# Delta-rule decoder block: spikes compared on GpSimd during the scan, first pair's spike term added by matmul, a new order of work, and one layer norm folded into the next

**Profile.** The page is one execution under the profiler, slowest core; times in us unless marked ns, Lnnn a source line. Parts: engine busy times, 40 slices in busy tenths (PEclk is TensorE's granted clock), DMA queues, the critical chain, the costliest instruction groups (busy, mean ns, idle before and its releaser), DMA issues. The chain is left out here.

```text
span 361.2 us, 9252 instructions; the slowest of 8 cores (355.3 to 361.2 us)
## 1 busy us (share of the span) xinstructions
PE 298.8 (83%) x3797; PEld 204.4 (57%) x3797; DVE 208.1 (58%) x523; ACT 163.0 (45%) x328; POOL 98.8 (27%) x127
## 2 busy tenths in 40 slices
PE   6899789678866779797978797888989979877994
PEld 3356565335433448244655774766869647444982
DVE  3899640487036723636888989699976333234112
ACT  3435434444354764635631422229474443541332
POOL 3696543064024043106000369621020010001000
PEclk9999999998999989999896889699999998898998
DMA  7610000080000000002000000000000069000001
GB/s 168 115 40 4 4 5 3 11 185 2 0 1 1 0 2 2 2 0 89 0 3 0 2 2 2 3 2 5 4 3 6 0 194 268 5 2 0 0 2 29
DMA packets 22147, 10.49 MB, mean 29 GB/s; under 512 B 11472, under 2 KB 20120, under 8 KB 22106
## 3 DMA queue, kind: packets, MB, share of 16 engines
q1 hardware_dynamic: 21746, 9.64, 10.8%
q10 hardware_dynamic: 360, 0.27, 0.3%
HBM read 9.64 MB, written 0.26 MB: 27 GB/s over the span
## 5 line engine op out<-in xcount | busy, mean ns | idle before, releaser
L50 PE MATMUL psum<-idle 128*128 128x512 bf16 x164 | 48.8, 410 | 2.8 <-PEq L65 1.6
L2052 PE MATMUL psum<-dr_kq,dr_kSq 64*64 64x64 f32 (+1 forms) x640 | 24.0, 235 | 5.9 <-DVE dr_CT_low L2694 3.1
L2052 PEld LDWEIGHTS psum<-dr_kq,dr_kSq 64*64 64x64 f32 (+1 forms) x640 | 22.2, 144 | 10.1 <-issue 6.6
L50 PEld LDWEIGHTS psum<-idle 128*128 128x128 bf16 x164 | 15.4, 103 | 20.4 <-issue 9.4
L1595 DVE SCALAR_TENSOR_TENSOR dr_charge<-dr_spent,dr_charge 128x32 f32<-128x32 f32 x64 | 12.2, 191 | 2.0
L953 POOL TENSOR_TENSOR xattn_exp<-xattn_exp,xattn_row_inv 128x512 f32<-128x512 f32 x8 | 8.2, 1042 | 18.9 <-DVE xattn_row_inv L929 18.9
L1599 DVE SCALAR_TENSOR_TENSOR dr_spent<-dr_charge 128x32 f32<-128x32 f32 x63 | 12.1, 191 | 2.1
L2524 POOL TENSOR_TENSOR dr_decay<-dr_alpha 128x256 f32<-128x256 f32 x4 | 3.3, 824 | 33.7 <-DVE dr_alpha L2592 33.7
L256 PE MATMUL psum<-attn_k,attn_q 32*64 32x64 f32 x512 | 9.0, 219 | 3.8 <-issue 3.3
L2671 DVE TENSOR_TENSOR dr_kq<-dr_kq,dr_decay 128x512 f32<-128x512 f32 x12 | 10.1, 859 | 2.9 <-PE psum L2052 2.9
L256 PEld LDWEIGHTS psum<-attn_k,attn_q 32*64 32x64 f32 x512 | 8.2, 133 | 5.5 <-issue 4.8
(11 more groups left out here) (441 smaller groups left out, 788.9 us busy)
## 6 DMA issues: line engine op xcount, KB each, us to landing
experts_w<-in_L_ffn_w_dram SPq DMA_DIRECT2D x16, 256.0 KB, 6.3
room<-in_L_attn_Wff_dram SPq DMA_DIRECT2D x3, 256.0 KB, 3.4
attn_x_rows<-in_x_dram SPq DMA_DIRECT2D x1, 256.0 KB, 4.4
attn_wq_rows<-in_L_attn_Wq_dram SPq DMA_DIRECT2D x1, 256.0 KB, 5.0
attn_wk_rows<-in_L_attn_Wk_dram SPq DMA_DIRECT2D x1, 256.0 KB, 6.0
attn_wv_rows<-in_L_attn_Wv_dram SPq DMA_DIRECT2D x1, 256.0 KB, 7.9
attn_wo_rows<-in_L_attn_Wo_dram SPq DMA_DIRECT2D x1, 256.0 KB, 6.0
ctx_rows<-in_ctx_dram SPq DMA_DIRECT2D x1, 256.0 KB, 5.7
```

What stands on the lines that cost most here:

```text
L50: self.nc.tensor.matmul(out, self.idle[:, :], self.idle[:, :].unsqueeze(1).to_broadcast([P, 512 // P, P]), start=True, stop=True)
L2052: last = nc.tensor.matmul(out[into[j], :, n, :], kS[x][r, n, keys], rhs[r, :, 1, :, :], start=True, stop=True)
```

**Timings so far.**

| what | value |
|---|---|
| time, median of 3 runs | 362.46 us (359.33 to 362.92) |
| the profiled execution's own time | 362.99 us |
| span of its slowest core | 361.2 us |
| spans of its 8 cores | 355.3 to 361.2 us |
| mean granted TensorE clock of the cores | 0.941 to 0.952 |
| busy: PE, PEld, DVE, ACT, POOL | 298.8, 204.4, 208.1, 163.0, 98.8 us |

**Reference program.**

```python
def _layernorm(x, axis=-1, eps=1e-05):
    m = jnp.mean(x, axis=axis, keepdims=True)
    v = jnp.var(x, axis=axis, keepdims=True)
    return (x - m) / jnp.sqrt(v + eps)
...
x = _layernorm(x + _L0_xattn_ref(...), axis=-1)
x = _layernorm(x + _L0_ffn_ref(x, ...), axis=-1)      # begins with xn = layernorm(x) * gamma + beta
x = _layernorm(x + _L1_attn_ref(x, ...), axis=-1)
...
# inside _L1_attn_ref: H = 8 heads, dk = dv = 64, T = 64 steps
    def step(carry, ins):
        s, mem = carry
        qt, kt, vt, dt, at, bt = ins
        mem = DECAY * mem + dt
        sg = jax.nn.sigmoid(SBETA * (mem - THR))
        hard = (mem > THR).astype(mem.dtype)
        spike = sg + jax.lax.stop_gradient(hard - sg)
        mem = mem - spike * THR
        alpha = jax.nn.sigmoid(at + asp * spike)
        beta = jax.nn.sigmoid(bt[..., None] + jnp.sum(spike * bsp, -1, keepdims=True))
        active = (jnp.sum(jnp.abs(spike), -1, keepdims=True) > 0).astype(qt.dtype)
        alpha = jnp.where(active > 0, alpha, jnp.ones_like(alpha))
        beta = beta * active
        s = s * alpha[..., None]
        pred = jnp.einsum('bhk,bhkv->bhv', kt, s)
        s = s + (beta * kt)[..., None] * (vt - pred)[:, :, None, :]
        out = jnp.einsum('bhk,bhkv->bhv', qt, s)
        return ((s, mem), out)
```

**Modification.** It does five things. (1) The separate layer norm ahead of the mixture goes. The mixture's first stage centres X by one matmul with a centring matrix, squares from PSUM, and uses the rstd of both norms together, 1/sqrt(var (1 + eps) + eps^2); the rstd of the one norm, and the product that puts the normed X back for the residual, are made beside it. (2) GpSimd compares the first 48 of the 64 steps with the threshold, one call for each tile, once the scan has passed step 48; VectorE compares the last 16 after the scan. (3) The spike term of tiles 0 and 1 is added by the diagonal matmuls as for tiles 2 and 3, and sigmoid reads PSUM. (4) GpSimd's clearing memsets stand behind three of its compares. (5) The calls of all four engines in the delta rule have a new order: norms and diagonals of tiles 2 and 3 earlier on TensorE and ScalarE, odd scalings later, and all merges behind the second solve on VectorE.

```diff
@@ -1060,11 +1063,9 @@
         @block.tensor
         def _(pe):
-            def average(g):
-                if g >= 3:
-                    pe.wait_ge(centred, g - 2)
-                nc.tensor.matmul(mean[g % 3][:, :], k.ones_mean[:, :], group(k.X, g), start=True, stop=True
-                                 ).then_inc(mean_ready, 1)
+            def subtract_mean(g):
+                nc.tensor.matmul(centre[g][:, :], k.centring[:, :], group(k.X, g), start=True, stop=True
+                                 ).then_inc(centre_ready, 1)
             def variance(g):
                 pe.wait_ge(squared, g + 1)
@@ -1082,9 +1083,11 @@
             for i in range(NG + 4):
                 if i < NG:
-                    average(i)
+                    subtract_mean(i)
                 if 1 <= i <= NG:
                     variance(i - 1)
+                if i == NG:
+                    k.warm(k.bank[2], 4)
...
@@ -1111,15 +1114,15 @@
         @block.vector
         def _(dve):
             dve.memset(unit_bias[:, :], 0.5 * UNIT_SHIFT * float(np.log(2.0))).then_inc(const_ready, 1)
-
-            def centre(g):
-                dve.wait_ge(mean_ready, g + 1)
-                dve.tensor_tensor(group(f.xn, g), group(k.X, g), mean[g % 3][:, :], ALU.subtract).then_inc(centred, 1)
+            dve.memset(both_eps[:, :], LN_EPS * LN_EPS).then_inc(const_ready, 1)
             def scale(g):
                 dve.wait_ge(rstd_ready, g + 1)
-                dve.wait_ge(squared, g + 1)
-                dve.tensor_tensor(group(f.xn, g), group(f.xn, g), rstd[g % 2][:, :], ALU.mult).then_inc(scaled, 1)
+                dve.tensor_tensor(group(f.xn, g), centre[g][:, :], rstd[g % 2][:, :], ALU.mult).then_inc(scaled, 1)
+
+            def residual(g):
+                dve.wait_ge(out_rstd_ready, g + 1)
+                dve.tensor_tensor(group(k.X, g), centre[g][:, :], rstd_out[g][:, :], ALU.mult).then_inc(out_ready, 1)
             def floor(g):
                 dve.wait_ge(n2_ready, g + 1)
...
             for i in range(NG + 6):
-                if i < NG:
-                    centre(i)
                 if 2 <= i < NG + 2:
                     scale(i - 2)
+                if 4 <= i < NG + 4:
+                    residual(i - 4)
                 if i == 4:
                     dve.wait_ge(mu_summed, 1)
                     dve.tensor_scalar(mu_n2[:, :], mu_bank, float(D), 1e-24, ALU.mult, ALU.max).then_inc(mu_floored, 1)
...
@@ -1150,17 +1153,21 @@
         @block.scalar
         def _(act):
-            act.wait_ge(const_ready, 1)
+            act.wait_ge(const_ready, 2)
             def square(g):
-                act.wait_ge(centred, g + 1)
-                if g >= 2:
-                    act.wait_ge(var_ready, g - 1)
-                act.activation(sq[g % 2][:, :], group(f.xn, g), ACT.Square).then_inc(squared, 1)
+                act.wait_ge(centre_ready, g + 1)
+                act.activation(sq[g % 2][:, :], centre[g][:, :], ACT.Square).then_inc(squared, 1)
+
+            def invert_out(g):
+                act.activation(log_out[g][:, :], var[g][:, :], ACT.Ln, bias=k.ln_eps[:, :]).then_inc(out_log_ready, 1)
+                act.wait_ge(out_log_ready, g + 1)
+                act.activation(rstd_out[g][:, :], log_out[g][:, :], ACT.Exp, scale=-0.5).then_inc(out_rstd_ready, 1)
             def invert(g):
                 act.wait_ge(var_ready, g + 1)
-                act.activation(log[g % 2][:, :], var[g % 2][:, :], ACT.Ln, bias=k.ln_eps[:, :]).then_inc(log_ready, 1)
+                act.activation(log[g % 2][:, :], var[g % 2][:, :], ACT.Ln, scale=1.0 + LN_EPS, bias=both_eps[:, :]
+                               ).then_inc(log_ready, 1)
                 act.wait_ge(log_ready, g + 1)
                 if g >= 2:
                     act.wait_ge(scaled, g - 1)
@@ -1179,6 +1186,8 @@
                     square(i)
                 if 1 <= i <= NG:
                     invert(i - 1)
+                if NG < i <= 2 * NG:
+                    invert_out(i - NG - 1)
...
@@ -1860,6 +1867,7 @@
...
+    LATE = 3 * T // 4
...
             pe.wait_ge(logn_ready, len(PAIRS))
+            pe.wait_ge(early_staged, upto(y))
             pe.wait_ge(spikes_staged, upto(y))
             sums = sums_bank(y)
...
@@ -1970,13 +1979,12 @@
         def project_gates(p):
             pe.wait_ge(v_kept, 2 * p + 2)
             for hp in range(DP):
-                last = nc.tensor.matmul(gate_banks(p)[:, hp, :], w.alpha[:, hp * P:(hp + 1) * P],
-                                        uT[:, 2 * p * TT:2 * (p + 1) * TT], start=(p == 0 or hp % 2 == 0), stop=(p == 0))
-            if p == 0:
-                last.then_inc(logits, 1)
+                nc.tensor.matmul(gate_banks(p)[:, hp, :], w.alpha[:, hp * P:(hp + 1) * P],
+                                        uT[:, 2 * p * TT:2 * (p + 1) * TT], start=(hp % 2 == 0), stop=False)
         def add_spikes(y):
+            pe.wait_ge(early_staged, upto(y))
             pe.wait_ge(spikes_staged, upto(y))
             for hp in range(DP):
                 for part in range(3):
...
         def count(y):
-            if y < 2:
-                pe.wait_ge(raised, 2)
-            else:
-                pe.wait_ge(sig_ready, NT)
+            pe.wait_ge(sig_ready, 2 * (y // 2) + 2)
@@ -2153,97 +2158,103 @@
         project_kq(0)
         values(0)
+        norms(0)
         query_norms(0)
-        norms(0)
-        norms(1)
         query_norms(1)
         diagonal(0)
         diagonal(1)
         values(1)
+        norms(1)
+        project_kq(1)
         values(2)
-        values(3)
-        project_kq(1)
-        project_gates(0)
         query_norms(2)
         query_norms(3)
+        diagonal(2)
+        diagonal(3)
         norms(2)
         norms(3)
-        diagonal(2)
-        diagonal(3)
+        project_gates(0)
+        add_spikes(0)
+        add_spikes(1)
+        values(3)
         count(0)
         count(1)
         project_gates(1)
         add_spikes(2)
         add_spikes(3)
         beta_sums(0)
-        beta_sums(1)
         count(2)
         count(3)
+        beta_sums(1)
+        beta_sums(2)
         neighbours(0)
+        beta_sums(3)
         neighbours(1)
-        beta_sums(2)
-        beta_sums(3)
         level(0, 1)
         level(1, 1)
+        level(2, 1)
+        level(3, 1)
...
-        level(3, 1)
+        level(2, 2)
         level(0, 3)
-        level(2, 2)
         level(1, 3)
+        warm_level(3, 3, 3)
+        warm_level(0, 5, 3)
+        warm_level(0, 4, 3)
+        warm_level(1, 4, 4)
+        level(2, 3)
         level(3, 2)
-        warm_level(0, 5, 3)
-        warm_level(0, 4, 4)
-        level(2, 3)
         warm_level(1, 5, 2)
         level(0, 4)
         level(1, 4)
+        warm_level(2, 4, 3)
         level(0, 5)
-        warm_level(3, 3, 3)
...
         couple(0)
         couple(1)
-        level(2, 5)
+        level(3, 4)
         extend(0)
         extend(1)
+        level(2, 5)
+        level(3, 5)
...
-        level(3, 5)
         solve(0)
         solve(1)
-        outputs(0)
-        floor_means(1)
-        floor_means(0)
-        head_means(0)
-        outputs(1)
         couple(2)
         couple(3)
         extend(2)
         extend(3)
         read_v(2)
         read_v(3)
+        floor_means(1)
+        outputs(0)
         corrected(2)
         corrected(3)
         solve(2)
         solve(3)
+        outputs(1)
+        floor_means(0)
+        head_means(0)
+        head_means(1)
         outputs(2)
-        head_means(1)
         outputs(3)
-        floor_means(3)
         floor_means(2)
         head_means(2)
+        floor_means(3)
         head_means(3)
         project_out(0, 2)
         project_out(2, 1)
@@ -2254,11 +2265,7 @@
         act.wait_ge(consts, 2)
         def sigmoid(y):
-            if y < 2:
-                act.wait_ge(raised, upto(y))
-                act.activation(flat(alpha[y]), flat(alpha[y]), ACT.Sigmoid).then_inc(sig_ready, 1)
-                return
-            act.wait_ge(spikes_added, 2)
+            act.wait_ge(spikes_added, 2 * (y // 2) + 2)
             act.activation(by_pair_of_heads(flat(alpha[y])), gate_bank(y), ACT.Sigmoid).then_inc(sig_ready, 1)
@@ -2386,23 +2393,22 @@
         square(1)
         log_queries(0)
         log_queries(1)
+        log_norms(0)
+        exp_norms(0)
         root_queries(0)
         root_queries(1)
-        log_norms(0)
-        exp_norms(0)
         query_eps(0)
         query_eps(1)
         keep_kSq(2)
         keep_kSq(3)
         square(2)
         square(3)
-        log_norms(1)
-        exp_norms(1)
         log_queries(2)
         log_queries(3)
+        log_norms(1)
         root_queries(2)
         root_queries(3)
-        query_eps(2)
+        exp_norms(1)
         act.preload_act_table(ACT.Sigmoid)
         sigmoid(0)
         sigmoid(1)
...
@@ -2504,6 +2511,14 @@
```

(200 more changed lines are left out.)

39 lines of the change are left out of this document (15 added, 24 removed).

**Outcome.** New time over old: 1.0118, so slower.

The changed kernel takes 365.97 us (median of 4, 365.32 to 368.44) against 361.77 us (359.33 to 362.92) before on the same chip: ratio 1.0118, 95% interval 1.0074 to 1.0163. It is 4.2 us slower where 9 us faster was forecast.

What follows compares the result with a forecast made beforehand. The prediction took a latency chain to bound the norm, and VectorE the delta rule from scan to second solve. 362.5 - 4.3 - 5.0 + 0.3 = 353.5 us, range 348.5 to 358.0 us, 0.90 for faster by over 1%.

Steps and rivals of the forecast that it cites:

- The norm: Ahead of the mixture: removed stage gives 4.2 us, squaring from PSUM about 0.5 us, less 0.4 us; net 4.3 us.
- the charge of 0.4 us: At the second norm: the residual's rstd and multiply now stand ahead of its floor, charged 0.4 us.
- The first gates: Behind the scan: norms, logarithms and table load fit inside the scan, so gates come some 3 us earlier.
- VectorE bound the delta rule up to the second solve: From the scan to the second solve: VectorE work leaving counts in full, 3.9 us, plus 1.1 us; together 5.0 us.
- the logit raises: In the delta rule: two groups of raises leave VectorE, 2 x 1.12 us.
- GpSimd's compares inside the scan: In the scan: compares and memsets end before GpSimd's first decay; 0.3 us charged for contention.
- The way to be slower named in the prediction: In the scan: GpSimd's reads delay VectorE 0.42 us on each of the last 32 operations, 13.4 us, giving 366.6 us.
- The longer tail of merges behind the second solve: Behind the second solve: with later waits on TensorE, it can eat the rest of the gain from earlier gates; no size.

**Why the prediction was wrong.**

The main cause of the slower result is TensorE's clock. In the changed kernel the granted clock falls to 0.50 behind the second solve (VectorE's, for the second pair of tiles) and stays there for 14 to 17 us on seven cores and 27 us on the slowest, while TensorE is busy without a pause. From the end of that solve to the end of the delta rule the cores took 34.0 to 40.0 us; with five filler matmuls in the 1.15 us of idle time ahead of TensorE's solve matmuls for the first pair the clock stayed at 1.00 and they took 28.0 us. On one chip the changed kernel was at 1.008 of the kernel before and the same kernel with the fillers at 0.980, 9.3 us apart. That one added line turns the change from slower to faster.

Step by step:

- The norm: removing its stage was to give 4.2 us, squaring from PSUM 0.5 us, with 0.4 us charged for the residual, net 4.3 us. Right: the stage took 9.1 us instead of 14.0, 4.9 us less; the charge of 0.4 us does not show. The step alone on the kernel before gave the same 9.2 us.
- The first gates were to come some 3 us sooner after the scan. Right: 4.1 us instead of 7.0.
- VectorE bound the delta rule up to the second solve, so 3.9 us of work that leaves it were to count in full, with 1.1 us more for the order, 5.0 us together. Mis-sized: it was worth 3.9 us in all. From the end of the scan to the end of the second solve the stages sum to -9.8 us (-2.9 - 1.6 + 0.6 - 5.9), but 5.9 us of that are merges, subtractions and TensorE work moved behind the solve: with the clock held, the stretch there takes 28.0 us instead of 22.1 and gives them back. Of the 3.9 us the compares are 1.8 us (the first gates came 5.9 us behind the scan with all compares on VectorE and 4.1 us with three quarters of them on GpSimd), where 1.65 us was counted; 2.1 us are left for the logit raises and the order, where 2.24 and 1.1 us were counted. The new end of the order is worth nothing by itself: with it put back and everything else changed, second solve and stretch together took 42.6 us, against 42.7 us with the new order and the clock held.
- GpSimd's compares inside the scan were charged 0.3 us. This term was mis-sized: the scan took 36.5 us instead of 33.8, 2.7 us more. Each 1.5 us compare held VectorE up by 0.5 to 0.8 us. With all compares back on VectorE the scan took 33.8 us and the gates came 0.9 us earlier overall, so this part of the change was a loss. The way to be slower named in the prediction was this mechanism, at 13.4 us, for a delay on each of 32 operations; the trace shows it once for each compare.
- The longer tail of merges behind the second solve was mentioned as something that could eat a gain, with no term of its own, and the clock of that stretch stood in the sum at nothing, without a reason. This is the step that failed and turned the sign: the clock fell to 0.50 there and cost 6 to 12 us. No duration was taken from behind the second solve, and the changed order took away what had stood between the small matmuls there: the large mean matmuls and the early subtraction. The fall cost 6 to 7.5 us on the seven cores that took 34.0 to 35.5 us for the stretch and 12 us on the one that took 40.0 us, and the slowest core sets the time.

The terms close on the traces. At full clock the change is worth 4.9 + 3.9 - 2.7 = 6.1 us; the median cores of the three kernels with five fillers give 5.4 to 6.1 us between the last add ahead of the norm and the end of the delta rule. There the median core of the kernel before took 189.0 us, and 189.0 - 6.1 + 12.0 = 194.9 us is about what the slowest core of the changed kernel took, 195.0 us. The slowest core of the kernel before took 191.6 us, 2.6 us over its median core, so the two slowest differ by 3.4 us, where the medians of the kernels differ by 4.2 us.

What stays open is what exactly made the clock fall. Ahead of the fall TensorE was busy for 2.63, 3.53, 4.00 and 2.85 us of four stretches of 4 us, all of it with matmuls on 64 or 32 rows, and idle for at most 1.4 us at a time. The fillers both closed the last gap and were full-size; no run told these two apart. Nor is it known what sets the moment of the fall: in the 16 cores of two profiled executions of the changed kernel it came 1.1 to 2.4 us behind the second solve, and within that range its length changed from 17 to 27 to 14 us.

**What to carry to other kernels.**

When a change reorders work, take the granted clock of each stretch as part of its price: list where TensorE's large matmuls and its waits will stand in the new order, and price the stretch at both levels of the clock. Work moved across a bound stage gains nothing if the stage behind it then carries it; add up both sides. An operation handed to GpSimd inside a chain on VectorE has to be charged with the delay of the chain, here 0.5 to 0.8 us for each.

**What the hardware showed that was not expected.**

- The clock stayed at 0.50 with TensorE busy in 4.00 of every 4.00 us, for 14 us at least and 27 us at most. The Trainium skill, page "TensorE: Matmul & The Clock Gate", section "What's actually happening", says that the throttled state is the default and activity releases it. The trace does not show what released it here: on the slowest core TensorE was busy through 27 us at 0.50, and on the other cores of the same run, with the same program, the clock rose some 11 to 13 us sooner.
- The same program on the same chip lost 6 us on some cores and 12 us on others, because the fall lasted 14 us or 27 us there, and in a second run six of the eight cores had the 27 us. Such a stage is not seen from one core.
- Each compare on GpSimd held VectorE up once, near its own start: three times a step with two different tensors as inputs (0.73 to 0.84 us instead of 0.19), and once two additions with a single tensor input each (0.37 and 0.80 us instead of 0.17). Steps later in the same compares kept 0.19 us, and the 128x1024 memsets of GpSimd held up none.
